# The stage between message passes of a two-layer graph network: one pipeline over node pairs in place of four stages

### Which function is being tuned?

```python
hidden = x @ Win.T + b_in
for l in range(3):
    Q = (hidden @ Wq[l].T + bq[l]).reshape(-1, 4, 64)      # K, V alike
    scores = einsum('ehd,egd->ehg', Q[src], K[tgt]) / 8
    msg = einsum('ehg,egd->ehd', softmax(scores), V[tgt]).reshape(-1, 256) + Eemb[l][edge_type]
    m = segment_sum(msg @ Wo[l].T + bo[l], src, num_segments=n_nodes)
    hidden = relu(layer_norm(hidden + m) * ln_g[l] + ln_b[l])
adjustment = relu(hidden @ W1.T + b1) @ W2.T + b2
x_out = x + adjustment
```

### What was edited?

`enter1`, `project1`, `carry_sums`, `update1` and `adjust1` go; `node_pass(head, tail)` stands for them, once before the first message pass (head None), once between passes, and once at the end (tail None). Its tail stages follow its head stages pair by pair, three to five pairs behind. All its steps are written out in place of loops, and so are the three layers. Four sets of gathered sums are held in place of two. Weights of both parts are loaded at its start. Separately, the loop of `attend0` gets a body of 48 edge pairs in place of 16.

```diff
-RING0, GP = 16, 4
+RING0, LOOP0, GP = 16, 48, 4
-def ring_steps(eng, body, total, first, last, slots=RING):
-    lead = -(-max(first, last) // slots) * slots
+def ring_steps(eng, body, total, first, last, slots=RING, lead=0):
+    lead = lead or -(-max(first, last) // slots) * slots
     turns = (total - lead - first) // slots
     for n in range(-first, lead):
-        body(n, n // slots, n % slots)
-    with eng.Fori(lead // slots, lead // slots + turns) as i:
-        for b in range(slots):
+        body(n, 0, n)
+    with eng.Fori(0, turns) as i:
+        for b in range(lead, lead + slots):
             body(i * slots + b, i, b)
...
-                ring_steps(dve, step, EP, ATTR - 1, WEIGH, RING0)
+                ring_steps(dve, step, EP, ATTR - 1, WEIGH, LOOP0, RING0)
...
+def node_pass(nc, g, a, head, tail):
+    update, project = head is not None, tail is not None
+    TB, LAST = 4, G1 * DG
...
+            def _(sp):    # loads of the head, then of the tail, then:
+                if update:
+                    sp.wait_ge(over_kept, CUT)
+                    sp.dma_start(g.o1.carries[0:ET, :]..., over_tiles[:, :, :]).then_inc(over_stored, 16)
+                if project:
+                    for n in range(PAIRS):
+                        done(sp, "rows_ready", n)
+                        sp.dma_start(rows(g.kvrows, n), kvo[:, n % 2, :, :]).then_inc(stored[n % 2], 16)
...
+            def _(pool):
+                def sums(n):
+                    done(pool, "turned", n - TB)
...
+                for n in range(TB, PAIRS + 5):
+                    if update and n < PAIRS:
+                        sums(n)
+                        overs(n)
+                    if project and within(n - 5):
+                        place(n - 5)
...
+            def _(pe):
+                for n in range(PAIRS + 5):
+                    if within(n):
+                        turn(n)
+                    if within(n - 3):
+                        turn_hid(n - 3)
+                    if within(n - 1):
+                        out(n - 1)
+                    if n == 3:
+                        pe.wait_ge(folded, 1)
+                    if project and within(n - 3):
+                        make_rows(n - 3)
+                    if not project and within(n - 4):
+                        show(n - 4)
+                    if not project and within(n - 3):
+                        hide(n - 3)
...
+            def _(act):
+                for n in range(PAIRS + 4):
+                    if within(n):
+                        take(n)
+                    if within(n - 3):
+                        take_hid(n - 3)
+                    if update and within(n - 2):
+                        keep(n - 2)
+                    if update and within(n - 1):
+                        square(n - 1)
+                    if not project and within(n - 3):
+                        hidden(n - 3)
...
+            def _(dve):
+                if update:
+                    add(0)
+                for n in range(PAIRS + 6):
+                    if update and within(n - 2):
+                        scale(n - 2)
+                    if project and within(n - 4):
+                        add_bias(n - 4)
+                    if not project and within(n - 5):
+                        adjust(n - 5)
+                    if update and within(n + 1):
+                        add(n + 1)
+                    if within(n - 1):
+                        centre(n - 1)
...
-        enter1(nc, g, a)
-        with nc.Fori(0, LAYERS) as l:
-            project1(nc, g, a, l)
-            attend1(nc, g)
-            carry_sums(nc, g.o1, SUM1)
-            update1(nc, g, a, l)
-        adjust1(nc, g, a)
+        node_pass(nc, g, a, None, 0)
+        for l in range(LAYERS):
+            attend1(nc, g, l)
+            node_pass(nc, g, a, l, l + 1 if l + 1 < LAYERS else None)
```

More of the change, by code:

```diff
@@ L2140, in _ @@
                 pair_steps(dve, step, 1, 0)
[L2143 to L2191, removed]
 G1 = HG - 1
@@ L2307, in attend1 @@
-def attend1(nc, g):
+def attend1(nc, g, l):
     o = g.o1
     FETCH, WINDOW, ASK, SHOW, LOOK, WEIGH, ADD, KEEP, STORE = 6, 3, 3, 2, 1, 3, 5, 6, 7
-    with Room(nc, "at") as r:
+    with Room(nc, f"at{l}") as r:
         pick = r.sbuf("pick", [P, 4, 4], I32)
@@ L2585, in ln_pair @@
     link(dve.tensor_tensor(z, z, over(s, 2, [P, 2, D]), ALU.mult))
-def update1(nc, g, a, l):
-    with Room(nc, "up") as r:
+def node_pass(nc, g, a, head, tail):
+    update, project = head is not None, tail is not None
+    TB, LAST = 4, G1 * DG
+    with Room(nc, f"np{head}" if update else "en") as r:
         wo = r.sbuf("wo", [P, KD, D])
-        em = r.sbuf("em", [P, KD, 3])
-        te = r.sbuf("te", [4, D])
-        gain, shift = r.sbuf("gain", [P, D]), r.sbuf("shift", [P, D])
-        tb = r.sbuf("tb", [P, 2, 2, 2, SUM1])
-        cs = r.sbuf("cs", [P, 2, 2, 4])
-        st = r.sbuf("st", [P, KD, PW])
-        ct = r.sbuf("ct", [4, PW])
-        z = r.sbuf("z", [P, 2, 2, D])
-        y = r.sbuf("y", [P, 2, D])
-        eps = r.sbuf("eps", [P, 1])
-        junk = r.sbuf("junk", [P, 2, D])
-        stat = r.sbuf("stat", [P, 2, 5, 2])
+        st = r.sbuf("st", [P, 2, KD, PW])
+        xt = r.sbuf("xt", [P, 2, KD, PW])
+        if update:
+            em = r.sbuf("em", [P, KD, 3])
+            te = r.sbuf("te", [4, D])
+            gain, shift = r.sbuf("gain", [P, D]), r.sbuf("shift", [P, D])
+            tb = r.sbuf("tb", [P, TB, 2, 2, SUM1])
+            ct = r.sbuf("ct", [4, 2, PW])
+            z = r.sbuf("z", [P, 2, 2, D])
+            y = r.sbuf("y", [P, 2, 2, D])
+            eps = r.sbuf("eps", [P, 1])
+            junk = r.sbuf("junk", [P, 2, D])
+            stat = r.sbuf("stat", [P, 2, 5, 2])
+            tops = r.sbuf("tops", [ORDERED, CUT, SUM1])
+            over_tiles = r.sbuf("over_tiles", [ORDERED, CUT, SUM1])
+        else:
+            b_in = r.sbuf("b_in", [P, D])
+        if project:
+            wq, wk, wv = (r.sbuf(f"w{n}", [P, KD, D]) for n in "qkv")
+            wkv = r.sbuf("wkv", [P, KD, KV])
+            bias = r.sbuf("bias", [P, 3, D])
+            bkv = r.sbuf("bkv", [P, KV])
+            qo = r.sbuf("qo", [P, 2, 2, D])
+            kvo = r.sbuf("kvo", [P, 2, 2, KV])
+        else:
+            w1, w2 = (r.sbuf(f"w{j}", [P, KD, D]) for j in (1, 2))
+            b1 = r.sbuf("b1", [P, KD])
+            b2 = r.sbuf("b2", [P, D])
+            h = r.sbuf("h", [P, 2, KD, PW])
+            o = r.sbuf("o", [P, 2, 2, D])
         pt = r.psum("pt", [P, KD, PW])
@@ L2606, in update1, with done @@
         po = r.psum("po", [P, 2, D])
-        pe_ = r.psum("pe", [3, D])
-        loaded, embedded, te_ready = (r.sem(n) for n in ("loaded", "embedded", "te_ready"))
-        ld = r.sems("ld", 2)
-        m = Marks(nc, r, ("added", "turned", "st_ready", "projected", "z_ready", "centred", "squared", "rooted", "scaled", "kept"))
-        chain = r.sems("step", 4)
+        pt2 = r.psum("pt2", [P, KD, PW])
+        pa = r.psum("pa", [P, 512])
+        pb = [r.psum(f"pb{t}", [P, 512]) for t in range(2)]
+        pd = r.psum("pd", [P, 512])
+        loaded, loaded_tail = r.sem("loaded"), r.sem("loaded_tail")
+        m = {n: r.sem(n) for n in ("added", "turned", "st_ready", "projected", "z_ready", "centred", "squared", "rooted", "scaled", "kept",
+                                   "hid_turned", "xt_ready", "rows_done", "rows_ready", "h_ready", "adjusted", "x_kept")}
+        got, carried, over_kept, over_stored = (r.sem(n) for n in ("got", "carried", "over_kept", "over_stored"))
+        embedded, te_ready, folded, step_a, step_c, step_s, step_x = (
+            r.sem(n) for n in ("embedded", "te_ready", "folded", "step_a", "step_c", "step_s", "step_x"))
+        ld_sum, ld_over = r.sems("ld_sum", TB), r.sems("ld_over", TB)
+        stored, placed = r.sems("stored", 2), r.sems("placed", 2)
+        def done(eng, name, n):
+            if n >= 0:
+                eng.wait_ge(m[name], n + 1)
+        within = lambda n: 0 <= n < PAIRS
         with nc.Block() as block:
@@ new lines, in _ @@
+                if update:
+                    sp.wait_ge(over_kept, CUT)
+                    sp.dma_start(g.o1.carries[0:ET, :].rearrange("(p c) d -> p c d", c=CUT), over_tiles[:, :, :]).then_inc(over_stored, 16)
+                if project:
+                    for n in range(PAIRS):
+                        done(sp, "rows_ready", n)
+                        sp.dma_start(rows(g.kvrows, n), kvo[:, n % 2, :, :]).then_inc(stored[n % 2], 16)
+                    for s in range(2):
+                        sp.wait_ge(stored[s], (PAIRS + 1 - s) // 2 * 16)
@@ new lines, in overs, with place @@
+                def overs(n):
+                    for t in range(2):
+                        pool.indirect_dma_start(out=tb[:, n % TB, 1, t, :], out_offset=None, in_=g.o1.carries[:, :],
```

(168 more changed lines are left out.)

359 lines of the change are left out of this document (66 added, 293 removed).

### What did one profiled run look like?

How to read it: one execution, slowest core, us unless ns; L and a number is a source line. 1 busy time by engine, 2 the same in 40 slices (tenths; PEclk the granted TensorE clock), 3 DMA queues, 4 the chain that set the end, 5 groups by cost and what they waited for, 6 DMA issues and landing times. The chain is left out here.

```text
span 7054.8 us, 108237 instructions
## 1 busy us (share of the span) xinstructions
PE 5114.0 (72%) x21591; PEld 3905.8 (55%) x21591; DVE 4684.5 (66%) x8064; ACT 3743.3 (53%) x12665; POOL 3025.7 (43%) x3027
## 2 busy tenths in 40 slices
PE   0103755998942995799997879999769999876747
PEld 0003443655521884577775467777447777644546
DVE  6723496666654333699995489999349999743454
ACT  0002364332211332599996289999339999822213
POOL 0144776555531000466664256666336666420000
PEclk9997876888875998899998689999679999957779
DMA  2211212887841000688885278888248888620000
GB/s 75 65 50 49 81 36 68 237 237 232 233 124 47 0 0 9 189 262 261 264 261 158 85 237 263 262 261 265 84 132 264 262 262 263 196 55 7 2 15 18
DMA packets 758472, 1035.98 MB, mean 147 GB/s; under 512 B 160849, under 2 KB 615878, under 8 KB 758110
## 3 DMA queue, kind: packets, MB, share of 16 engines
q1 hardware_dynamic: 575938, 589.96, 27.6%
q0 software_dynamic: 129056, 389.87, 19.6%
q10 hardware_dynamic: 53312, 54.60, 2.2%
HBM read 720.59 MB, written 311.85 MB: 146 GB/s over the span
## 5 line engine op out<-in xcount | busy, mean ns | idle before, releaser
L2443 ACT ACTIVATE at_wv<-at_kv,at_att 128x64 f32<-128x64 f32 x9408 | 2335.2, 341 | 7.3 <-DVE at_att L2522 7.3
L2425 PE MATMUL at_pm<-at_wv,at_same 128*128 128x256 f32 x7056 | 1783.2, 389 | 0.0
L2381 POOL DMA_INDIRECT at_kv<-kvrows,at_pick x1176 | 1135.6, 966 | 900.5 <-PE at_pm L2425 632.3
L2425 PEld LDWEIGHTS at_pm<-at_wv,at_same 128*128 128x128 f32 x7056 | 1252.9, 191 | 121.7
L2487 DVE TENSOR_TENSOR at_qk<-at_pq,at_kv 128x1536 f32<-128x1536 f32 x588 | 1031.3, 1754 | 17.8 <-PE at_pq L2412 17.8
L2493 DVE TENSOR_REDUCE at_own<-at_qk 128x24 f32<-128x1536 f32 x588 | 1032.4, 1756 | 10.3
L2412 PE MATMUL at_pq<-at_qw,at_here 128*128 128x256 f32 x2352 | 621.7, 388 | 90.4 <-DMA at_qw<-places 65.0
L2423 PEld LDWEIGHTS at_pm<-at_kv,at_same 128*128 128x128 f32 x2352 | 400.2, 189 | 471.4 <-issue 200.4
L2390 POOL TENSOR_TENSOR at_wv<-at_kv,at_att 128x512 f32<-128x512 f32 x588 | 623.6, 1061 | 54.2 <-DVE at_att L2522 39.6
L2423 PE MATMUL at_pm<-at_kv,at_same 128*128 128x64 f32 x2352 | 437.3, 268 | 221.1 <-ACT at_new L2463 214.9
L2412 PEld LDWEIGHTS at_pq<-at_qw,at_here 128*128 128x128 f32 x2352 | 453.6, 194 | 166.1 <-issue 104.0
(11 more groups left out here) (631 smaller groups left out, 8184.9 us busy)
## 6 DMA issues: line engine op xcount, KB each, us to landing
o_sums<-at_new SPq DMA_DIRECT2D x588, 320.0 KB
at_qw<-places SPq DMA_DIRECT2D x1176, 128.0 KB
at_spread<-o_ranks SPq DMA_DIRECT2D x294, 256.0 KB
o_sums<-ga_new ACTq DMA_DIRECT2D x196, 272.0 KB
g_ut<-places SPq DMA_DIRECT2D x392, 132.0 KB
ga_spread<-o_ranks SPq DMA_DIRECT2D x98, 256.0 KB
at_kv<-kvrows,at_pick POOLq DMA_INDIRECT x1176
kvrows<-pj_kvo SPq DMA_DIRECT2D x39, 448.0 KB, 2.6
```

Of the source, the lines that this page charges most:

```text
L2381: pool.indirect_dma_start(out=kv[:, c, t, :], out_offset=None, in_=g.kvrows[:, :], in_offset=bass.IndirectOffsetOnAxis(ap=pick[:, c // 2, ...
L2425: mm = pe.matmul(p[:, 0:D], picks, wv[:, c % 4, t, h, :], start=(h == 0), stop=(h == G1 - 1))
L2443: ins = act.activation(wv[:, c % 4, t, h, s * DG:(s + 1) * DG], kv[:, c, t, (G1 + h) * DG:(G1 + h + 1) * DG], ACT.Copy, scale=att[:, c // ...
```

### What were the times without the change?

| what | value |
|---|---|
| time, median of 3 | 7062.79 us (7061.44 to 7063.6) |
| the profiled execution: own time, span | 7056.57 us, 7054.8 us |
| busy PE / DVE / ACT / POOL over the span | 72% / 66% / 53% / 43% |
| mean granted clock of PE (1 is full speed) | 0.874 |
| `enter1` begins | 2741 us |
| the first add of `update1` in the first layer | 3846.75 us |
| the first `update1` ends, the next `project1` ends | 3968 us, 4055 us |
| `attend0`, its first and last sum on PE | 1238.4 us, 2012.2 us |

### Did it help?

Run time went down by 4.7%.

The kernel takes 6725.94 us (6722.47 to 6730.91, 4 runs) where the kernel before took 7063.19 us (7061.44 to 7069.23, 4 runs): ratio 0.9525, 95% interval 0.9514 to 0.9537, 337 us less. The profiled execution took 6730.91 us over a span of 6729.1 us, at a mean granted clock of 0.902 on PE; 326 us of span are to be accounted for.

The account below looks back on a forecast made before the run. TensorE and the vector engine were both expected near 9 us a pair in the fused stage; gains of 108 + 100 + 18 + 21 + 15, about 262 us, less 20 us for waits, gave 6820 us, range 6740 to 6950 us.

Parts of the forecast that it names:

- the clock that stays at half: Rival: clock 0.50 through the fused stage, some 250 us for 209, kernel near 7100 us; slower by over 0.2%: chance 0.05.
- The fused stage between passes: Update, room change and projection between two passes, fused: 155 us for 209, 54 us less, twice.
- the term for filling and draining: In the fused stage: about 28 us filling at low clock and 13 us draining, added to about 114 us of TensorE work.
- The last stretch: Update and adjustment at the end: 122 + 128 us and some 10 between become about 160 us, 100 us less.
- The entry: Entry (61 us) and first projection overlap, with TensorE as their limit: 18 us less.
- Rooms and early fetches: Between a pass and the first add: one room fewer and sums fetched ahead give some 7 us, three times.
- The loop of the first block's attention: Vector engine loses 39 us to issue there, mostly at loop ends; 3 turns for 11 bring 15 us back.
- The reserve: Whole kernel: 20 us taken off the summed gain for waits of an in-order pipeline with everything near its limit.

### Why the prediction had the direction right and the size too small

The main cause of the 337 us is that TensorE, which limits these stages, lost its gaps and its half clock: a pair's tail work (the next layer's projections, or the adjustment) now runs in the gaps of the head work (sums, output projection, layer norm). Between two passes TensorE was busy 171 of 209 us before, with a granted clock of 0.50 through the 122 us of the update; it is busy 124 of 137 us now, at 0.96. With the tail alone put behind the head of all pairs, and all the rest of the change kept, the kernel took 6880.56 us for 6725.94: 155 us of the 337 (147 by the ratios to the kernel before). With unread products added there to keep TensorE busy it took 6848.19 us, so some 32 of the 155 are the clock that the overlap holds up, and 122 the rest of what it does in this kernel.

Those 122 us are not what overlap is worth against separate stages at their best. The changed kernel has one set of banks for the projections. With the tail alone, TensorE waited 1.50 us a pair until the vector engine had emptied them: 6.9 us a pair, where the kernel before, with two sets, had 5.17. By an estimate from these two, 13 x 1.74 = 22.6 us at each of three projections, some 68 of the 122 us are this wait, which the overlap hides; no run has the new code with the tail behind the head and two sets of banks. And the kernel before with one unread product a pair needed 237 us between two passes, for 271 without it and 202 in the changed kernel: half of the 69 us gained there can be had without any fusion.

The other 180 us or so came without overlap. Between the traces of the kernel before and of the one with the tail behind the head, they are 29 in the first block's attention (its loop), 103 in the last stretch, 21 and 20 between the passes, 3 at the entry and 3 in the passes.

**The clock.** The prediction halved TensorE's work in the update, as at full clock, and took the clock that stays at half for the strongest way to the slower side. That rival did not come about: the half clock of the update was no property of its work. In the kernel before TensorE paused 0.94 us at most pairs of 8.7 us, and was granted 0.50 for 122 us, at 83% busy. One unread product a pair, put into that pause, brought the clock to full 22 us into the stage and the kernel to 6962.56 us for some 7069: 107 us less for more work, without any fusion. The fused stage had full clock by its third pair (0.98 over the steady 105 us). With the tail put behind the head, the clock went up and down: 0.84 over 8 us, then 0.50 over the next 8, after a pause of 2.23 us. The Trainium skill, in "TensorE: Matmul & The Clock Gate", section "A second HAM failure mode: psum-queue depth-cycling", reports a kernel in which short idle spells between groups of products made the clock go up and down; the trace with the tail behind the head agrees. In the update of before the clock did not go up and down, it stayed at 0.50.

**The fused stage between passes: 155 us predicted, 136 measured.** This is the step that failed: the term for filling and draining, by its size. The sum put 28 us of filling and 13 of draining on top of 114 us for all of TensorE's work. But the filling does head work of three pairs and the draining tail work of the last ones, and both are in the 114 already. Measured, the stage is 24.0 us to the first projection, 110.6 us of thirteen projections (9.2 us a pair, 5.0 to 8.5 for the last four, with less or no head work beside them) and 1.8 us of the last addition. At the period of 9.19 us thirteen pairs are 119.5 us, so the work was even 6 us more than the 114 put down for it, and filling and draining together added 17 us where the sum had 41. The clock, too, was at 0.98 over the 105 us that begin 7 us into the stage, where the sum had the whole filling at the low clock. The stage took 18 us less than predicted, twice.

**The last stretch: 100 us less for the stage predicted, 129 measured.** The prediction added filling and draining to TensorE's work here too, 160 us for a stage of 132, and it named the overlap as the source. With the tail behind the head this stretch still took 213 us for 316 of before, so only 27 of the 130 us are the overlap. The rest came from the new code of the two parts by themselves: the adjustment took 128 us at a clock of 0.77 before, with one buffer for each kind of its rows, and 82 us at 0.95 with two of each, even run alone; the update took 76 us at 0.57 for 122 at 0.50. What of that is the second buffers, the higher clock, and the copies and loops that went is not separated.

**The entry: 18 us less predicted, 27 measured.** TensorE limits it as said, busy 93 of 99 us in the changed kernel. With the tail put behind the head it took 151.0 us for 153.8 before, so 24.6 us hang on the overlap as the kernel is built. But there the hidden rows took 32 us, for 61 in the kernel before, and the projection 91 for 75, the wait for its one set of banks in it. By the estimate of 22.6 us for that wait, separate stages in the new code with two sets would come within some 2 us of the fused entry; what made the hidden rows faster is not separated.

**Rooms and early fetches: 7 us for each pass predicted, none in sum.** The first add came 1.7, 0.3 and 1.3 us earlier, and the next pass began 4.8 and 4.7 us later behind the last row. From the last message to the first gather it is 22.0 us in both kernels. One room fewer saved 4.4 us further on: from the store of the carried sums to the first add it is 8.7 us for 13.1. But 4.0 us were lost between, from the first issue of that gather to TensorE's first product with its rows, here in the kernel after and then in the one before:

```profile
3756.91 0.98 POOL L2504 DMA_INDIRECT np_tops<-o_sums,g_o_tail  x1 [19.73 <-POOLq L82]
...
3767.61 4.38 PE L2585 MATMUL np_pt<-np_tops,g_o_after 98*98 98x320 f32 x8 [3.01 <-DMA np_tops<-o_sums,g_o_tail]
```

```profile
3814.16 0.98 POOL L2544 DMA_INDIRECT cy_last<-o_sums,g_o_tail  x1 [19.71 <-DVEq L2539]
...
3820.86 12.18 PE L2552 MATMUL cy_pc<-cy_last,g_o_after 98*98 98x320 f32 x32 [11.71 <-DMA cy_last<-o_sums,g_o_tail]
```

All weights of head and tail now load at the room's start, beside that gather. The share of the DMA engines while it is under way, in the kernel after and then in the one before:

```profile
3758.00:3762.00 4.00, 0.00 (x0) 0.00 (x0) 0.00 (x0) 0.00 (x0) 2.89 (x4) 0.50 0.80 182
3762.00:3766.00 4.00, 1.87 (x4) 0.34 (x4) 0.06 (x1) 0.37 (x1) 3.08 (x4) 0.50 1.09 309
```

```profile
3818.00:3822.00 4.00, 1.14 (x2) 0.69 (x3) 0.00 (x0) 0.00 (x0) 0.93 (x1) 0.50 0.23 63
```

The share (the last number but one) is 0.80 and 1.09 for 0.23, and TensorE began 10.7 us after the first issue, where it was 6.7. That the weights' loads are the reason is argued, not shown: no kernel with later loads was run. Nor was one for the longer exit.

**The loop of the first block's attention: 15 us predicted, 29 measured.** The prediction took under half of 39 us that the vector engine sat idle ahead of one instruction, with no releaser in the profile, and called them mostly loop ends. With the body put back to 16 pairs the kernel took 6771.33 us, and that attention 779.5 us for 745.4. Eight loop ends fewer are worth 28 to 37 us, about 4 us each. At that instruction the wait fell by 16.6 us, about what was predicted, but only 7.1 of them came back with the body of 16; and 22.5 us of it stay, in 18 waits with only three loop ends, so part of it was never the loop's. What the prediction left out is the vector engine's wait for TensorE's sums, 18.0 us before and 4.9 after, which came back to 18.8 with the body of 16. The granted clock does not tell the bodies apart: 0.85 to 0.88 over that attention in three traces with the short one, 0.88 to 0.89 in three with the long. The Trainium skill, in "Advanced Engine Details and Errata", section "Control Flow Timing", gives about 51 ns for a branch and 108 ns with a comparison. No run here times one alone; the 4 us for each end are far more than that, and what they consist of was not looked for.

**The reserve.** 20 us were kept back for waits of an in-order pipeline near all its limits. Between the passes there were hardly any: in the steady part TensorE runs from one period into the next without a gap. In the last stretch it was idle 15 of 133 us, most of that until the sums of the first pairs had come, at a mean clock of 0.87.

In sum: 36 (two stages between passes), 29 (last stretch), 9 (entry), 14 (loop), 3 (the passes themselves) and 20 (reserve) too little, 27 too much (rooms), which is the 84 us between the 242 predicted and the 326 of the traces. The time lay 14 us under the range.

### What carries over to other kernels?

When stages that share a limiting engine are put into one pipeline, take the sum of that engine's work as the time, and add to it only the time in which that engine is idle or at the lower clock at either end: filling and draining do work that the sum holds already (here 17 us came on top of 119.5). Read an engine's clock together with its pauses: a stage at half clock with a short wait in every period is a stage in which an unread product, or another stage's work, may be worth more than it costs. And ask of each part that is rewritten what it would gain alone: here the adjustment run alone went from 128 to 82 us, more than the 27 us that overlap gave the whole last stretch, and the projection run alone got slower.

### What did the runs show of the hardware?

In the update of before TensorE was busy 100.8 of 122 us, with one pause of about 0.94 us in most periods of 8.7, and was never granted more than 0.50. With the pause closed by 1.06 us of products the clock was full 22 us later, and stayed so for most of the stage although TensorE was then busy only 2.7 to 3.8 of every 4 us. With the tail behind the head, it fell back within two pairs of its rise, after pauses of 0.7 and 2.2 us. Eight ends fewer of the first attention's loop, of 11, shortened it by 28 to 37 us, about 4 us each.
